# Two more output projections as plain fp32 products, and one weight split moved three slots later, in a fused linear-attention and ternary-MLP kernel

## The chip, the cores and the metric

The kernel runs on 1 core of one Trainium2 chip. The metric is the device time of one launch in microseconds (us), the median of several runs. The engines of the core are TensorE (PE in the profile), VectorE (DVE), ScalarE (ACT), GpSimd (POOL) and SyncE (SP), which here only issues DMAs. Each runs its own list of instructions in order; semaphores tie them together.

## The reference

Input `x` is 1024 tokens of 256 features. With 16 query heads, 4 key and value heads of 128 (four query heads share one key head), all in fp32:

```python
q, k, v = x @ Wq.T, x @ Wk.T, x @ Wv.T            # 16 x 128, 4 x 128, 4 x 128 columns
q, k = rope(q), rope(k)                           # q*cos + rotate_half(q)*sin
qf, kf = elu(q) + 1, elu(k) + 1
# causal linear attention, token by token:
state += kf[:, None] * v[None, :];  z += kf
out = (qf @ state) / (qf . z + 1e-6)
x1 = layernorm(x + out @ Wo.T)
g  = silu(x1 @ t(w1).T) * (x1 @ t(w3).T)          # t(): ternary weights, -s, 0 or +s
y  = layernorm(x1 + g @ t(w2).T)
```

The change touches `out @ Wo.T`, the output projection, alone; what it computes is the same.

## The kernel before, in words

**Tiling.** The tokens are cut into 4 pairs of two chunks of 128. For each pair there are 4 groups (one key head with its 4 query heads). One *slot* is one (pair, group, chunk): slot n is pair n // 8, group (n % 8) // 2, chunk n % 2, 32 slots in all. In slot n TensorE computes the scores (L515 in pair 0, L532 later), then some projections of later work (`items`), then the output projection of slot n - 2, then turns (transposes) the attention rows of slot n - 1 (L572), and attends (L551, L553, L557). Each engine has a function `slot(n)` that writes its share of a slot; their order in the code is the order on the engine.

**Units.** The projected and rotated tensors are counted in units: unit 5p is the keys of pair p, units 5p+1 to 5p+4 its four query groups. A unit goes through TensorE `project` (L451), ScalarE `swap_halves` (two copies `by_sin<-ps`), GpSimd `times_sin` (L1540) and VectorE `times_cos` (L1069), VectorE `rotated` (L1076, the sum of the two), ScalarE `exps` (L844), VectorE `feature` (L1087). Units share two buffers and their banks of PSUM, so `project(u)` waits until `times_cos(u - 1)` has read unit u - 1 (semaphore `v_cos`). In slot 5 the kernel projects the first half of unit 7, in slot 6 its second half, in slot 7 the first half of unit 8.

**Products.** Most matmuls are split products: each fp32 operand is a high part (fp32r, a copy by ScalarE) and a low part (the rest, a subtraction), and three fp32r products low x high, high x high, high x low are summed. For the output projection that takes `at_hi` (ScalarE, `split_attn`, L794), `at_lo` (VectorE, L1162), and split weights `wo_hi`, `wo_lo`: 4 heads x 3 = 12 matmuls of 128 x 256 a slot (L599). The output weight has four pieces, numbered 6 to 9, one for each group. `wo_hi` is a copy of ScalarE; `wo_lo` is a subtraction by GpSimd (`split_weight`, L1522) for 7, 8, 9 and by VectorE (L1059) for 6.

**Plain products.** In the first `PLAIN_OUT` = 2 slots (both chunks of group 0 in pair 0) the output projection is a plain fp32 product instead (`plain_out_project`, L581): 4 matmuls, with the turned attention copied in fp32 to `at_plain` (a part of `x_all`, free at that time) and the weight taken as it was loaded, `raw_piece(6)`. No `at_lo` is made.

**Order around the change.** `HIGH` is the order in which ScalarE makes the high parts, `BY_POOL` the order in which GpSimd makes low parts; a wait for one counts its place in them. Before, piece 7 is split in slot 2 by both. SyncE loads the first half of `x_all` (over `at_plain`), then `xt` and the rope tables of pair 2, after scores have been made `PLAIN_OUT` + 3 times.

Of the kernel before, what the change touches and what calls it, by code (L numbers as in the profile page):

```python
# [7 lines left out]
P = 128  # L8
# [41 lines left out]
def build(nc, x_seq, x_t, wk_t, w_in, wo_t, w1_t, w3_t, w13_t, w2_t, w2_rest, masks, tables, out):  # L50
    with ExitStack() as ctx:
# [61 lines left out]

        kft_first = x_all[:, CHUNKS // 2:, :]

        PLAIN_OUT = 2
        at_plain = x_all[:, 0:2, :].rearrange("p c d -> p (c d)")

        v1_odd = raw[:, 0:2 * GROUPS * VS].rearrange("p (c g d) -> p c g d", c=2, g=GROUPS)
# [30 lines left out]
        y_ps = ps[:, 7, :].rearrange("p (c d) -> p c d", c=2)  # L150
# [130 lines left out]
        def pgc(n):  # L281
            return n // 8, n % 8 // 2, n % 2
# [4 lines left out]

        K, Q0, Q1, Q2, V, Q3 = range(6)
        SLOT = {K: 0, Q0: 1, V: 2, Q1: 3, Q2: 4, Q3: 5, 6: 6, 7: 3, 8: 4, 9: 5}
        HIGH = [K, Q0, Q1, Q2, Q3, 7, 8, V, 9, 6]  # L290
        BY_POOL = [K, Q0, Q1, Q2, Q3, 7, 8, 9]
        BY_DVE = [V, 6]
        PIECE_OF_UNIT = [K, Q0, Q1, Q2, Q3]

        def raw_piece(i):
            s = SLOT[i]
            at = raw[:, s * PIECE:(s + 1) * PIECE] if s < 3 else raw_ffn[:, (s - 3) * PIECE:(s - 2) * PIECE]
            return at.rearrange("p (k n) -> p k n", k=KT if i < 6 else REP)
# [7 lines left out]
        def loaded(eng, i):  # L306
            if i == K:
                for k in range(KT):
                    eng.wait_ge(s_k[k], 16)
                return  # L310
            eng.wait_ge(s_w[SLOT[i]], 32 if i in (7, 8, 9) else 16)
# [41 lines left out]
        def _(sp):  # L353
# [26 lines left out]

            sp.wait_ge(p_sc, PLAIN_OUT + 3)
            sp.dma_start(x_all[:, early, :], x_src[:, early, :]).then_inc(s_x, 16)
# [33 lines left out]
        def _(pe):  # L416
# [157 lines left out]

            def plain_out_project(n):
                pe.wait_ge(a_at, n + 1)
                if n == 0:
                    loaded(pe, 6)
                wo = raw_piece(6)
                for h in range(REP):  # L580
                    nc.tensor.matmul(y_ps[:, n, :], at_plain[:, h * P:(h + 1) * P], wo[:, h, :],  # L581
                                     start=(h == 0 and n == 0), stop=False, skip_group_check=True)

            def out_project(n):
                pair, g, c = pgc(n)
                if n < PLAIN_OUT:
                    plain_out_project(n)
                    return
                pe.wait_ge(v_al, n + 1 - PLAIN_OUT)
                if g == 0 and c == 0 and pair:  # L590
                    pe.wait_ge(v_y, pair)
                if (pair == 0 and c == 0 and g) or n == 8:
                    wait_split(pe, 6 + g)
                for h in range(REP):
                    hh = g * REP + h
                    ah, al = attn_parts(n)
                    for m, (ap, wp) in enumerate([(al, wo_hi), (ah, wo_hi), (ah, wo_lo)]):

                        last = nc.tensor.matmul(y_ps[:, c, :], ap[:, h * P:(h + 1) * P], wp[:, hh, :],  # L599
                                                start=(hh == 0 and m == 0 and c == 0),  # L600
                                                stop=(hh == HEADS - 1 and m == 2), skip_group_check=True)
                if g == GROUPS - 1 and c:
                    last.then_inc(p_y, 1)
# [188 lines left out]
        def _(act):  # L792
# [10 lines left out]
            def split_weight(i):  # L803
                loaded(act, i)
                copy(split_piece(i)[0], raw_piece(i)).then_inc(a_w, 1)
# [127 lines left out]
            def slot(n):  # L933
                pair, j = divmod(n, 8)
                nxt = unit(pair + 1, 0)
                more = pair + 1 < PAIRS
                if n >= 2:
                    split_attn(n - 2)
                if j == 0 and pair:
                    exps(unit(pair, 2))  # L940
                if j == 2 and pair:
                    exps(unit(pair, 3))
                if j == 4:
                    exps(unit(pair, 4))
                if j == 5 and more:
                    exps(nxt)
                if j == 6 and more:
                    exps(nxt + 1)
                    if pair:
                        k_high(pair + 1)  # L950
                if 7 <= n < SLOTS - 1:
                    q_high(n + 1)
                if j == 0:
                    swap_halves(unit(pair, 3))
                if j == 0 and pair:
                    copy_v(2 * pair + 1)
                if n == 2:
                    split_x(1)
                    split_weight(7)
                    split_weight(8)  # L960
                if n == 3:
                    split_weight(V)
                    exps(3)
                    split_weight(9)
                if (n == 2) if pair == 0 else (j == 1):
                    swap_halves(unit(pair, 4))
                if j == 2 and more:
                    copy_v(2 * pair + 2)
                if j == 3 and more:
                    swap_halves(nxt)  # L970
                if j == 4 and more:
                    swap_halves(nxt + 1)
                if j == 6 and more:
                    swap_halves(nxt + 2)
                if n == 4:
                    split_weight(6)
                if n == 6:
                    k_high(1)
                if n == 10:
                    sum_weights()  # L980
                if j == 4 and pair == PAIRS - 1:
                    split_x1(pair - 1, at_ps)
                if j == 5 and 0 < pair < PAIRS - 1:
                    split_x1(pair - 1, misc_ps)
                if j in (6, 7) and more:
                    copy_k(2 * pair + j - 4, misc_ps)
                if j == 7 and pair + 2 < PAIRS:
                    split_x(pair + 2)
                if not more and j >= 2:
                    i = 2 * (j - 2)  # L990
                    tanh(i)
                    tanh(i + 1)
                    split_gate(i)
                    split_gate(i + 1)
                if n == 30:
                    normalise(0, 0)
                    normalise(0, 1)
# [520 lines left out]
        def _(pool):  # L1518
            def split_weight(i):
                hi, lo = split_piece(i)  # L1520
                pool.wait_ge(a_w, HIGH.index(i) + 1)
                nc.gpsimd.tensor_tensor(lo, raw_piece(i), hi.bitcast(F32), ALU.subtract).then_inc(g_w, 1)  # L1522
# [12 lines left out]
            def times_sin(u):  # L1535
                pair = u // UNITS
                pool.wait_ge(a_sh, u)
                pool.wait_ge(s_cs[pair % 2], 16 * (pair // 2 + 1))
                sin = cs[pair % 2][:, 1, :].unsqueeze(1).to_broadcast([P, REP, PT])
                nc.gpsimd.tensor_tensor(by_sin[u % 2][:, :, :], by_sin[u % 2][:, :, :], sin, ALU.mult).then_inc(g_sin, 1)  # L1540
# [35 lines left out]
            def slot(n):  # L1576
                pair, j = divmod(n, 8)
                nxt = unit(pair + 1, 0)
                more = pair + 1 < PAIRS
                if j == 3 and pair:  # L1580
                    power(pair - 1)
                if 7 <= n < SLOTS - 1:
                    q_low(n + 1)
                if (n == 1) if pair == 0 else (j == 0):
                    times_sin(unit(pair, 3))
                if n == 2:
                    split_weight(7)
                if (n == 2) if pair == 0 else (j == 1):
                    times_sin(unit(pair, 4))
                if n == 3:  # L1590
                    split_weight(8)
                if j == 3 and more:
                    times_sin(nxt)
                if n == 4:
                    split_weight(9)
                if j == 4 and more:
                    times_sin(nxt + 1)
                if j == 6 and more:
                    times_sin(nxt + 2)
                if n == 3:  # L1600
                    wait_split(pool, K)
                    wait_split(pool, Q0)
                    nc.gpsimd.memset(v1_odd[:, :, :, HD:VS], 1.0).then_inc(g_set, 1)
                if j == 6 and more:
                    k_low(pair + 1)
                if not more and j >= 2:
                    i = 2 * (j - 2)
                    gate_low(i)
                    gate_low(i + 1)
                if n == 29:  # L1610
                    power2(0)
# [64 lines left out]
```

## Time and profile before

| | us |
|---|---|
| median of 3 runs | 267.93 (267.88 to 268.22) |
| the profiled execution | 268.31 |
| its span (first to last instruction) | 266.5 |
| TensorE busy | 258.9 (97%) |
| VectorE busy | 210.4 (79%) |
| ScalarE busy | 146.7 (55%) |
| GpSimd busy | 131.9 (50%) |

The granted clock of TensorE is full from the start to about 262 us. Times in the rows are counted from the start of the span. A matmul's own row shows its latency (0.28 us for a 128 x 256 fp32r product), while 12 of them in a row take 1.44 us, since they overlap; in the chain of waits, where such rows are put together, the length of a row is the time that it adds. A plain fp32 matmul has two records, so L581 shows x8 for 4 matmuls.

### The profile page before, as it was taken

Reading aid. Unit: us, or ns where it says so; the run is one execution under the profiler, and the core shown is the slowest. Engines: PE = TensorE matmul, PEld = TensorE weight load, DVE = VectorE, ACT = ScalarE, POOL = GpSimd, SP = SyncE. Lnnn points to the kernel's source line nnn. Section 1 sums busy time; section 2 is a strip of 40 time slices with the busy share of each in tenths; the row PEclk is TensorE's granted clock in tenths of the full one; section 3 lists DMA queues with packets and bytes.
Section 4 is the critical chain, followed back from the end, with each engine's and each line's share of the span. In section 5 each row is a group of like instructions: output and inputs, shape, how many; then the busy total and the mean of one; then the engine's idle time right before and its main releaser. Section 6 shows DMA issues by size and latency. Waiting matters only on the chain.

```text
span 266.5 us, 5237 instructions
## 1 busy us (share of the span) xinstructions
PE 258.9 (97%) x1996; PEld 244.4 (92%) x1996; DVE 210.4 (79%) x390; ACT 146.7 (55%) x216; POOL 131.9 (50%) x89
## 2 busy tenths in 40 slices
PE   8999999989999999999999999999999999999992
PEld 7968888979999999999999999999999999999881
DVE  2876969998865979978949699899978859557565
ACT  4695777547454846392833554736264474434751
POOL 0896676704583264448525455194655416213452
PEclk9999999999999999999999999999999999999996
DMA  7944000503900010000000000000000000100102
GB/s 263 405 141 157 0 2 1 160 0 102 333 17 2 0 42 1 2 0 2 0 0 2 1 2 0 5 0 0 2 0 2 0 2 0 41 2 0 43 0 79
DMA packets 5796, 12.10 MB, mean 45 GB/s; under 512 B 546, under 2 KB 2572, under 8 KB 5772
## 3 DMA queue, kind: packets, MB, share of 16 engines
q1 hardware_dynamic: 5340, 11.12, 12.0%
q10 hardware_dynamic: 432, 0.66, 0.7%
q8 instruction: 16, 0.26, 0.4%
q14 instruction: 8, 0.07, 0.1%
HBM read 10.73 MB, written 1.05 MB: 44 GB/s over the span
## 4 chain that ended last, share of the span: by engine, by line
PE 93%; DVE 2%; ACT 2%; issue 1%; POOL 1%; POOLq 0%; ACTq 0%; DVEq 0%
PE ps L451 19%; PE ps L599 16%; PE ps L551 10%; PE ps L553 9%; PE ps L641 6%; PE ps L532 6%; PE ps L572 5%; PE ps L427 3%; PE ps L667 3%; PE ps L481 3%; PE ps L557 2%; PE ps L515 2%; PE ps L463 2%; PE ps L502 1%; PE ps L581 1%
## 5 line engine op out<-in xcount | busy, mean ns | idle before, releaser
L1540 POOL TENSOR_TENSOR by_sin<-by_sin,cos_sin 128x1024 f32<-128x1024 f32 x18 | 43.9, 2439 | 48.9 <-ACT by_sin L794 48.9
L794 ACT ACTIVATE by_sin<-ps 64x1024 f32<-64x1024 f32 (+1 forms) x40 | 39.1, 978 | 30.5 <-PE ps L451 29.6
L1545 POOL TENSOR_TENSOR q_lo<-qf,q_hi 128x512 fp32r<-128x512 f32 x24 | 36.2, 1510 | 30.0 <-ACT q_hi L794 30.0
L553 PE MATMUL ps<-state,qf 128*128 128x129 f32 x224 | 43.3, 275 | 0.0
L451 PE MATMUL ps<-xc_lo,w_hi 128*128 128x256 f32 x144 | 42.9, 298 | 0.0
L451 PE MATMUL ps<-xc_hi,w_lo 128*128 128x256 f32 x144 | 40.6, 282 | 0.0
L451 PE MATMUL ps<-xc_hi,w_hi 128*128 128x256 f32 x144 | 40.6, 282 | 0.0
L1069 DVE TENSOR_TENSOR by_cos<-ps,cos_sin 128x1024 f32<-128x1024 f32 x18 | 22.0, 1222 | 17.9 <-ACT by_sin L794 17.7
L553 PEld LDWEIGHTS ps<-state,qf 128*128 128x128 f32 x224 | 34.0, 192 | 0.0
L599 PE MATMUL ps<-wo_hi,at_lo 128*128 128x256 f32 x116 | 32.9, 284 | 1.0 <-DVE at_lo L1162 1.0
L599 PE MATMUL ps<-wo_lo,at_hi 128*128 128x256 f32 x116 | 32.7, 282 | 0.0
L599 PE MATMUL ps<-wo_hi,at_hi 128*128 128x256 f32 x116 | 32.6, 281 | 0.0
L1573 POOL TENSOR_TENSOR w_hi<-by_cos,w_hi 128x256 fp32r<-128x256 f32 x20 | 14.7, 743 | 34.1 <-ACT w_hi L794 34.1
L451 PEld LDWEIGHTS ps<-xc_lo,w_hi 128*128 128x128 f32 x144 | 27.3, 189 | 3.1 <-issue 2.1
L451 PEld LDWEIGHTS ps<-xc_hi,w_hi 128*128 128x128 f32 x144 | 27.3, 190 | 1.9 <-issue 1.1
L1076 DVE SCALAR_TENSOR_TENSOR by_cos<-by_cos,by_sin 128x1024 f32<-128x1024 f32 x18 | 27.0, 1502 | 1.8 <-POOL by_sin L1540 1.8
L844 ACT ACTIVATE qf<-by_cos,neg_one 128x1024 f32<-128x1024 f32 x15 | 17.3, 1152 | 19.5 <-PE ps L557 13.7
L451 PEld LDWEIGHTS ps<-xc_hi,w_lo 128*128 128x128 f32 x144 | 27.3, 190 | 0.0
L1162 DVE TENSOR_TENSOR at_lo<-ps,at_hi 128x512 fp32r<-128x512 f32 x29 | 19.8, 684 | 7.2 <-ACT at_hi L794 7.2
L794 ACT ACTIVATE at_hi<-ps 128x512 fp32r<-128x512 f32 x29 | 17.2, 592 | 14.9 <-PE ps L572 14.7
L551 PE MATMUL ps<-raw,probs 128*128 128x129 f32 x128 | 24.8, 275 | 0.0
L599 PEld LDWEIGHTS ps<-wo_hi,at_lo 128*128 128x128 f32 x116 | 21.8, 188 | 1.3 <-DVE at_lo L1162 1.2
(159 smaller groups left out, 669.4 us busy)
## 6 DMA issues: line engine op xcount, KB each, us to landing
raw_ffn<-wo_t SPq DMA_DIRECT2D x4, 512.0 KB, 3.3
raw_ffn<-w_t SPq DMA_DIRECT2D x3, 640.0 KB, 4.6
raw_ffn<-w_in SPq DMA_DIRECT2D x3, 512.0 KB, 7.7
xt<-x_t SPq DMA_DIRECT2D x4, 256.0 KB, 6.5
raw<-w_in SPq DMA_DIRECT2D x2, 512.0 KB, 6.1
x_all<-x_seq SPq DMA_DIRECT2D x2, 512.0 KB, 6.4
out<-x_all SPq DMA_DIRECT2D x7, 128.0 KB, 1.7
cos_sin<-tables SPq DMA_DIRECT2D x3, 256.0 KB, 4.5
```

The source lines that it names most:

```text
L451: last = nc.tensor.matmul(dst[:, h, :], wp[:, k, h * P:(h + 1) * P], xp[:, k, :], start=(k == 0 and m == 0), stop=(k == KT - 1 and m == 2))
L532: last = nc.tensor.matmul(score_ps, kp, qp, start=(m == 0), stop=(m == 2))
L551: last = nc.tensor.matmul(o, probs[:, h * P:(h + 1) * P], values, start=True, stop=chunk == 0)
L553: last = nc.tensor.matmul(o, qf[(GROUPS * pair + g) % 2][:, h, c * P:(c + 1) * P], state[:, g, 0:VW], start=False, stop=True)
L599: last = nc.tensor.matmul(y_ps[:, c, :], ap[:, h * P:(h + 1) * P], wp[:, hh, :], start=(hh == 0 and m == 0 and c == 0), stop=(hh == HEADS ...
L794: return nc.scalar.activation(out_ap, in_ap, ACT.Copy)
L844: nc.scalar.activation(dst, by_cos[u % 2][:, :, :], ACT.Exp, bias=neg_one[:, :]).then_inc(a_ex, 1)
L1069: nc.vector.tensor_tensor(by_cos[u % 2][:, :, :], unit_ps(u), table(pair, 0), ALU.mult).then_inc(v_cos, 1)
L1076: nc.vector.scalar_tensor_tensor(by_cos[u % 2][:, :, :].rearrange(flat), by_cos[u % 2][:, :, :].rearrange(flat), 1.0, by_sin[u % 2][:, :, ...
L1162: nc.vector.tensor_tensor(lo, at_ps, hi.bitcast(F32), ALU.subtract).then_inc(v_al, 1)
L1540: nc.gpsimd.tensor_tensor(by_sin[u % 2][:, :, :], by_sin[u % 2][:, :, :], sin, ALU.mult).then_inc(g_sin, 1)
L1545: nc.gpsimd.tensor_tensor(q_lo[n % 2][:, :, :], qf[(GROUPS * pair + g) % 2][:, :, c * P:(c + 1) * P], q_hi[n % 2][:, :, :].bitcast(F32), A ...
```

## The change

`PLAIN_OUT` goes from 2 to 4: the output projections of slots 2 and 3 (group 1, chunks 0 and 1 of pair 0), made in slots 4 and 5, become plain products with `raw_piece(7)`. Piece 7 is therefore first needed split in slot 12 (as the projection of slot 10); its split moves from slot 2 to slot 5 on ScalarE and on GpSimd, and 7 goes to the end of `HIGH` and `BY_POOL`. The index in `y_ps` becomes the chunk. SyncE's loads behind `PLAIN_OUT + 3` now follow the scores of slot 6 instead of slot 4. The two last parts of the diff but one belong to ScalarE's `slot(n)`, those behind them (from the removal under `n == 2` without `split_x`) to GpSimd's.

```diff
-        PLAIN_OUT = 2
+        PLAIN_OUT = 4
...
-        HIGH = [K, Q0, Q1, Q2, Q3, 7, 8, V, 9, 6]
-        BY_POOL = [K, Q0, Q1, Q2, Q3, 7, 8, 9]
+        HIGH = [K, Q0, Q1, Q2, Q3, 8, V, 9, 6, 7]
+        BY_POOL = [K, Q0, Q1, Q2, Q3, 8, 9, 7]
...
             def plain_out_project(n):
                 pe.wait_ge(a_at, n + 1)
-                if n == 0:
-                    loaded(pe, 6)
-                wo = raw_piece(6)
+                _, g, c = pgc(n)
+                if c == 0:
+                    loaded(pe, 6 + g)
+                wo = raw_piece(6 + g)
                 for h in range(REP):
-                    nc.tensor.matmul(y_ps[:, n, :], at_plain[:, h * P:(h + 1) * P], wo[:, h, :],
+                    nc.tensor.matmul(y_ps[:, c, :], at_plain[:, h * P:(h + 1) * P], wo[:, h, :],
                                      start=(h == 0 and n == 0), stop=False, skip_group_check=True)
...
-                if (pair == 0 and c == 0 and g) or n == 8:
+                if c == 0 and PLAIN_OUT <= n < PLAIN_OUT + 8:
                     wait_split(pe, 6 + g)
...
                 if n == 2:
                     split_x(1)
-                    split_weight(7)
                     split_weight(8)
...
                 if n == 4:
                     split_weight(6)
+                if n == 5:
+                    split_weight(7)
...
-                if n == 2:
-                    split_weight(7)
                 if (n == 2) if pair == 0 else (j == 1):
                     times_sin(unit(pair, 4))
...
                 if j == 4 and more:
                     times_sin(nxt + 1)
+                if n == 5:
+                    split_weight(7)
                 if j == 6 and more:
                     times_sin(nxt + 2)
```

GpSimd in slots 1 to 6, before. The `by_sin` rows are `times_sin` of units 3, 4, 5, 6 and 7, the `wo_lo` rows the splits of pieces 7, 8 and 9:

```order
L1540 TENSOR_TENSOR by_sin1<-by_sin1,cos_sin0 128x1024
L1522 TENSOR_TENSOR wo_lo<-raw_ffn,wo_hi 128x1024
L1540 TENSOR_TENSOR by_sin0<-by_sin0,cos_sin0 128x1024
L1522 TENSOR_TENSOR wo_lo<-raw_ffn,wo_hi 128x1024
L1540 TENSOR_TENSOR by_sin1<-by_sin1,cos_sin1 128x1024
L1603 MEMSET raw 128x8x2
L1522 TENSOR_TENSOR wo_lo<-raw_ffn,wo_hi 128x1024
L1540 TENSOR_TENSOR by_sin0<-by_sin0,cos_sin1 128x1024
L1540 TENSOR_TENSOR by_sin1<-by_sin1,cos_sin1 128x1024
```

The same stretch of GpSimd after the change, where the `wo_lo` rows are pieces 8, 9 and 7:

```order
L1542 TENSOR_TENSOR by_sin1<-by_sin1,cos_sin0 128x1024
L1542 TENSOR_TENSOR by_sin0<-by_sin0,cos_sin0 128x1024
L1524 TENSOR_TENSOR wo_lo<-raw_ffn,wo_hi 128x1024
L1542 TENSOR_TENSOR by_sin1<-by_sin1,cos_sin1 128x1024
L1605 MEMSET raw 128x8x2
L1524 TENSOR_TENSOR wo_lo<-raw_ffn,wo_hi 128x1024
L1542 TENSOR_TENSOR by_sin0<-by_sin0,cos_sin1 128x1024
L1524 TENSOR_TENSOR wo_lo<-raw_ffn,wo_hi 128x1024
L1542 TENSOR_TENSOR by_sin1<-by_sin1,cos_sin1 128x1024
```

A weight split has gone from between the products with sine of units 3 and 4 to between those of units 6 and 7.

VectorE before, from `rotated(5)`, the last row of slot 4, through slot 5 to the start of slot 6. `den` to `attn` is the division of the attention by its denominator, `probs` the masked scores, the `kft` row `feature(5)`, the row behind it `rotated(6)`:

```order
L1076 SCALAR_TENSOR_TENSOR by_cos1<-by_cos1,by_sin1 128x1024
L1162 TENSOR_TENSOR at_lo<-ps,at_hi 128x512
L1146 TENSOR_SCALAR den<-ps 128x4
L1149 TENSOR_TENSOR state<-ps,state 128x129
L1151 RECIPROCAL rden<-den 128x4
L1156 TENSOR_TENSOR attn<-ps,rden 128x512
L1140 TENSOR_TENSOR probs<-ps,const 128x512
L1087 SCALAR_TENSOR_TENSOR kft<-kft,by_cos1 128x1024
L1076 SCALAR_TENSOR_TENSOR by_cos0<-by_cos0,by_sin0 128x1024
L1162 TENSOR_TENSOR at_lo<-ps,at_hi 128x512
```

VectorE after the change, the same stretch:

```order
L1078 SCALAR_TENSOR_TENSOR by_cos1<-by_cos1,by_sin1 128x1024
L1148 TENSOR_SCALAR den<-ps 128x4
L1151 TENSOR_TENSOR state<-ps,state 128x129
L1153 RECIPROCAL rden<-den 128x4
L1158 TENSOR_TENSOR attn<-ps,rden 128x512
L1142 TENSOR_TENSOR probs<-ps,const 128x512
L1089 SCALAR_TENSOR_TENSOR kft<-kft,by_cos1 128x1024
L1078 SCALAR_TENSOR_TENSOR by_cos0<-by_cos0,by_sin0 128x1024
L1164 TENSOR_TENSOR at_lo<-ps,at_hi 128x512
```

The `at_lo` of slot 3 is gone (so is that of slot 2, one slot earlier); that of slot 4, the last row, stays behind `rotated(6)`.

## Rows read from the trace of the kernel before

**Rows 1.** The page's first part: busy time, share of the span, instructions of each engine.
```profile
PE 258.9 (97%) x1996; PEld 244.4 (92%) x1996; DVE 210.4 (79%) x390; ACT 146.7 (55%) x216; POOL 131.9 (50%) x89
```

**Rows 2.** What TensorE waited for, whole span: us in total, times, longest.
```profile
PE ps L599 <- DVE at_lo L1162: 1.0, 1, 1.0
```

**Rows 3.** Chain that ended last, 28 to 75 us: start us, us, what, instructions.
```profile
33.58 1.73 PE ps L581 x8
...
54.78 1.71 PE ps L599 x12
...
58.93 0.86 PE ps L515 x2
59.79 1.42 PE ps L451 x12
61.21 1.44 PE ps L599 x12
...
64.64 0.86 PE ps L515 x2
65.50 1.42 PE ps L451 x12
```

**Rows 4.** Timeline of VectorE: start, us, engine, line, operation, out<-in, count, [idle before <-releaser].
```profile
51.75 2.37 DVE L1076 SCALAR_TENSOR_TENSOR by_cos<-by_cos,by_sin 128x1024 f32<-128x1024 f32 x1
54.05 0.68 DVE L1162 TENSOR_TENSOR at_lo<-ps,at_hi 128x512 fp32r<-128x512 f32 x1
...
56.31 1.22 DVE L1087 SCALAR_TENSOR_TENSOR kft<-kft,by_cos 128x1024 f32<-128x1024 f32 x1
57.45 1.22 DVE L1076 SCALAR_TENSOR_TENSOR by_cos<-by_cos,by_sin 128x1024 f32<-128x1024 f32 x1
58.58 0.69 DVE L1162 TENSOR_TENSOR at_lo<-ps,at_hi 128x512 fp32r<-128x512 f32 x1
...
61.99 1.22 DVE L1059 TENSOR_TENSOR wo_lo<-raw_ffn,wo_hi 128x1024 fp32r<-128x1024 f32 x1
63.34 1.22 DVE L1069 TENSOR_TENSOR by_cos<-ps,cos_sin 128x1024 f32<-128x1024 f32 x1
```

**Rows 5.** Timeline of GpSimd, 8 to 78 us.
```profile
13.50 2.36 POOL L1522 TENSOR_TENSOR w_lo<-raw_ffn,w_hi 128x1024 fp32r<-128x1024 f32 x1
...
35.74 2.39 POOL L1540 TENSOR_TENSOR by_sin<-by_sin,cos_sin 128x1024 f32<-128x1024 f32 x1 [1.70 <-ACT by_sin L794]
...
50.65 2.39 POOL L1540 TENSOR_TENSOR by_sin<-by_sin,cos_sin 128x1024 f32<-128x1024 f32 x1 [1.37 <-ACT by_sin L794]
63.39 2.38 POOL L1540 TENSOR_TENSOR by_sin<-by_sin,cos_sin 128x1024 f32<-128x1024 f32 x1 [10.34 <-ACT by_sin L794]
```

**Rows 6.** Timeline of ScalarE, 22 to 78 us.
```profile
54.16 1.15 ACT L844 ACTIVATE kft<-by_cos,neg_one 128x1024 f32<-128x1024 f32 x1 [2.02 <-DVE by_cos L1076]
...
59.03 1.15 ACT L844 ACTIVATE qf<-by_cos,neg_one 128x1024 f32<-128x1024 f32 x1 [1.47 <-PE ps L557]
61.25 2.06 ACT L794 ACTIVATE by_sin<-ps 64x1024 f32<-64x1024 f32 x2 [1.07 <-PE ps L451]
...
69.32 0.62 ACT L794 ACTIVATE xc_hi<-xt 128x512 fp32r<-128x512 f32 x1
```

**Rows 7.** Timeline of VectorE, 166 to 186 us.
```profile
170.32 1.22 DVE L1087 SCALAR_TENSOR_TENSOR qf<-qf,by_cos 128x1024 f32<-128x1024 f32 x1
171.46 2.57 DVE L1236 SCALAR_TENSOR_TENSOR w_hi<-raw_ffn,scale,xt 128x1280 fp32r<-128x1280 f32 x1
...
179.64 2.55 DVE L1236 SCALAR_TENSOR_TENSOR w_hi<-raw_ffn,scale,raw 128x1280 fp32r<-128x1280 f32 x1
```

**Rows 8.** Timeline of GpSimd, 166 to 186 us.
```profile
171.40 1.28 POOL L1545 TENSOR_TENSOR q_lo<-qf,q_hi 128x512 fp32r<-128x512 f32 x1 [7.26 <-ACT q_hi L794]
...
178.60 2.25 POOL L1545 TENSOR_TENSOR q_lo<-qf,q_hi 128x512 fp32r<-128x512 f32 x1
```

**Rows 9.** DMA issues, 44 to 62 us: size and time to landing.
```profile
xt<-x_t SPq DMA_DIRECT2D x1, 256.0 KB, 4.3
```

## The prediction

> **What bounds the kernel now.** I began with the page's first part [rows 1]: TensorE is busy for 258.9 of 266.5 us, so a microsecond is won only where TensorE stands still or does less. Next, the list of TensorE's waits: behind the start-up one real wait is left, 1.0 us on `at_lo` of VectorE, once [rows 2]. The chain of waits in order of time shows where: in slot 5, before the split output projection of slot 3, whose twelve products begin at 54.78 [rows 3]. TensorE had ended its products at 53.77 (54.78 less the 1.01 of idle). From there on the chain is TensorE alone, without a gap, through slots 6 and 7 (58.93, 59.79, 61.21, 64.64, 65.50). So a delay of TensorE there goes into the end whole, and a gain too, unless another engine has less slack than the gain.
>
> Then the timelines of VectorE and GpSimd, beside each other, since the change moves work there. `rotated(5)` on VectorE takes 2.37 us, from 51.75 to 54.12 [rows 4], where the same instruction takes 1.22 at 57.45. GpSimd's product with sine ran from 50.65 to 53.04 [rows 5], and 54.12 is 1.08 after that: VectorE stood still while GpSimd worked. Late in the kernel it goes in both directions: GpSimd's subtraction at 178.60 takes 2.25 where the one at 171.40 takes 1.28 [rows 8]. I read this as a lock between the two for instructions that take both inputs from SBUF, held for a whole instruction. Instructions that read PSUM (`at_lo`, 0.68, `by_cos<-ps`) don't grow. The Trainium skill has the same in "SBUF — State Buffer", section "SBUF: two separate sides": an exclusive lock on a shared pair of ports, the one that starts first has it for the whole instruction. By that, the trace agrees: 53.04 + 1.08 = 54.12.
>
> **The change part by part.**
>
> *Plain products, slots 4 and 5.* Four plain matmuls add 1.73 us to the chain, twelve split ones 1.44 (the rows at 33.58 and 61.21) [rows 3]: +0.29 twice, **+0.58**, on TensorE and in full. The Trainium skill, in "FP8 and Floating Point Precision", section "TensorE Precision Notes", counts four passes for true fp32; by it and three single passes for a split product, an estimate would be 1.44 x 4/3 = 1.92, +0.96 for both; here the row of the same shape decides.
>
> *The wait in slot 5.* It goes, as `at_plain` is a copy of ScalarE that had long been there. Before, the projection ended at 54.78 + 1.71 = 56.49. Now: first products end at 53.77 + 0.29 = 54.06, plus 1.73 = 55.79. **TensorE is 0.70 ahead** (0.58 paid, 1.01 idle and 0.27 of refilling saved). What is late next is the division, which was behind `at_lo` on VectorE: without that 0.60 (54.05 to 54.65) `attn` is done at 55.20 and `probs` at 55.80, just in time. The scores of slot 6 start at 58.23, not 58.93.
>
> *Two `at_lo` less on VectorE, ScalarE's copies the same size.* The one in slot 4 lies in slack: what follows waits for ScalarE's `by_sin` and for GpSimd until 53.04. No more than the above.
>
> *SyncE.* The load of `x_all` and behind it `xt` of pair 2 and tables leave after the scores of slot 6, about 59.1 instead of 45.6. `xt` lands 4.3 us after its issue [rows 9], say by 65; its first reader starts at 69.32 [rows 6]. Hidden, with 4 us to spare; 0.
>
> *The split leaves slot 2.* On GpSimd it stood just ahead of the product with sine at 35.74, before which GpSimd had nothing to do for 1.70 us, waiting for ScalarE [rows 5]: 0 gained.
>
> *The split comes to slot 5.* On ScalarE the copy follows `exps(5)` at 54.16 [rows 6] and fills idle time until 56.3. On GpSimd nothing is waiting from 53.04 to 63.39 (10.34 idle, [rows 5]), so by GpSimd alone it is free: 2.36 us. But VectorE needs the lock just then. `feature(5)` runs from 55.71 (0.60 before its old start, 56.31) to 56.93, GpSimd asks at 56.35, and `rotated(6)` asks at 56.85. Who comes next is shown at 178.60: GpSimd had been waiting, VectorE's next instruction of the kind began at 179.64, directly after its last, and took 2.55 [rows 7, 8]. GpSimd was done at 180.85, and VectorE 1.34 later, at 182.19, which is what 1280 elements take at 1.08 us for 1024 (1.35). GpSimd went first. So the split runs from 56.93 to 59.2 (2.36 less 0.09 already spent), and `rotated(6)` ends at 59.2 + 1.08 = **60.28**, where it ended at 58.67.
>
> *What hangs on that: `at_lo` of slot 4.* It follows `rotated(6)`: done at 60.90. TensorE is ready for it at 61.21 - 0.70 = 60.51 and waits 0.4 us; with the refilling (54.73 to 56.49 is 1.75 from the end of `at_lo` to the end of the twelve) it ends at 62.65. It ended at 61.21 + 1.44 = 62.65 before. **The 0.70 is given back.**
>
> *And then slot 7.* In slot 6 VectorE does, behind `rotated(6)`: `at_lo`, division, mask, `feature(6)`, the split of piece 6 (start 61.99, that is 3.32 after the end of `rotated(6)`), `by_cos` of unit 7 [rows 4]. Before, the split of piece 6 ended at 63.21, just ahead of GpSimd's product with sine for unit 7 at 63.39. Now it starts at 60.28 + 3.33 = 63.61. ScalarE starts `exps(6)` at 60.32, ends at 61.47, swaps unit 7 until 63.55 (2.06, [rows 6]), and GpSimd starts at 63.62. Both want the lock that `feature(6)` holds until 63.70. If GpSimd gets it: the product with sine ends at 65.95 (+2.25), the split of piece 6 at 67.03, `by_cos` of unit 7 at 68.17 (0.08 overlap, 1.22). TensorE wants to project unit 8 at 65.50 and needs that `by_cos`. Its twelve products then end at 68.17 + 1.75 = 69.92; before, 65.50 + 1.42 = 66.92. **+3.0 us**. Nothing behind makes it more: GpSimd's low part of the keys then ends at 69.3 and that of q at 70.6 (2.3 and 1.3 more), and the scores of slot 8, which read them, come at about 74. Nothing wins it back, as the chain is TensorE's alone.
>
> **The sum.** -0.70, +0.70, +3.00 = +3.0 us. On the profiled execution (span 266.5, time 268.31) that is 271.3; the median is 0.38 lower than that execution, so 267.93 + 3.0 = **270.9**.
>
> **The rivals.**
>
> *VectorE first in slot 6.* The starts that I get, 63.61 and 63.62, are a tie. For GpSimd: at 171.40 it started 0.06 before VectorE's next (171.46), went undelayed (1.28), and VectorE's took 2.57 [rows 7, 8]. Against: here VectorE may be first by a hair, which a rule of first come would settle its way. Then the split of piece 6 ends at 64.83, `by_cos` at 65.98, the products at 67.73: +0.8 against 66.92. Time 268.7.
>
> *VectorE keeps the lock in slot 5*, for `rotated(6)` directly behind `feature(5)`. Then `rotated(6)` ends at 58.07, the split runs from there to 60.35, `feature(6)` begins at about 60.3, nobody is in the way, and the gain stands: 267.93 - 0.70 = 267.2, the case that ends on the other side. 178.60 speaks against it.
>
> *Only the gain is lost*, since in slot 6 `feature(6)` or its successors slip in early enough: 267.9. It needs `by_cos` of unit 7 by about 65.5, 0.5 earlier than in the better order of the tie.
>
> *More than that*: the load of `xt` is late by over 4 us, or the loads of the MLP weights, which wait for the split of piece 6 and so leave at about 67 instead of 63.3, reach a reader; above 271.6.
>
> **How the numbers follow.** GpSimd first twice, 270.9: 0.45. First in slot 5 only, 268.7: 0.30. VectorE first in slot 5, 267.2: 0.11. Only the gain lost, 267.9: 0.07. Above 271.6 or anything else: 0.07. The range from 268.0 to 271.6 takes in the first two with half of what lies between. A measurement of this kernel tells 0.2% (0.54 us) from no change: faster 0.11, same 0.07, slower 0.82 (the first two and the last).
>
> **What would show each step.** The plain product (L581 before) on the chain twice more with 1.73; no wait on `at_lo` before it in slot 5. On GpSimd a `wo_lo` row at 56.35 of about 2.9 us; on VectorE `rotated(6)` with about 3.4 us (56.85 to 60.28) instead of 1.22: if it has 1.22, the step on slot 5 is wrong. In slot 6 the row of `wo_lo` on VectorE with 3.4 us and TensorE idle for some 2.7 us before L451 in slot 7, released by `by_cos` L1069: if that row has 1.22 and the idle time is 0.5, the rival holds. The prediction is wrong altogether if the lock doesn't cover the split of piece 7 (GpSimd's row at 2.36, VectorE's unchanged), or if later slots have slack that I don't see in the chain.

## The result, and the profile after

The changed kernel takes 268.98 us (median of 20 runs), the kernel before 268.00 in the same comparison (20 runs): a ratio of 1.0034, 95% interval 1.0024 to 1.0044, so 0.6 to 1.2 us **slower**. The direction was forecast, the size was not: 3.0 us were forecast, under 1 came. The profiled execution has a span of 266.8 us against 266.5.

These 0.3 us of the two spans hide an accident of the start: the first products took 8.27 us in the trace before (from 4.45) and 7.87 in this one (from 4.41), and everything behind is 0.45 earlier. That the change has no part in it is shown by two traces of one and the same kernel (experiments 8 and 10 below), whose scores of slot 4 start at 44.62 and at 44.07. So I compare a distance inside the trace, from the scores of slot 4 to those of slot 8. Before:

```profile
44.60 1.02 PE L515 MATMUL ps<-qf,x_all 128*128 128x512 f32 x2
...
70.99 0.48 PE L532 MATMUL ps<-q_hi,kt_lo 128*128 128x512 f32 x1
```

and after (timeline of TensorE: start, us, engine, line, operation):

```profile
44.15 1.02 PE L515 MATMUL ps<-qf,x_all 128*128 128x512 f32 x2
...
71.31 0.48 PE L532 MATMUL ps<-q_hi,kt_lo 128*128 128x512 f32 x1
```

That is 26.39 us before and 27.16 after: +0.77, within the interval. Whatever the change does, it does in these four slots.

TensorE's list of waits, whose one real wait was [rows 2], now has two, beside the start-up and two waits in the MLP (0.4 us together) that both kernels have:

```profile
PE ps L451 <- DVE by_cos L1071: 0.6, 1, 0.6
...
PE ps L600 <- DVE at_lo L1164: 0.4, 1, 0.4
```

The chain that ended last, where TensorE alone stood in [rows 3] from 54.78 on:

```profile
56.47 3.29 DVE by_cos L1078
59.76 0.60 DVE at_lo L1164
...
63.17 1.13 DVE wo_lo L1061
64.30 1.15 DVE by_cos L1071
...
65.58 1.66 PE ps L451 x12
67.24 1.44 PE ps L600 x12
```

From 50.2 to 65.5 it now runs mostly over VectorE. The large piece is the 3.29 us of `rotated(6)`; the last one, behind the split of piece 6 (L1061), is `by_cos` of unit 7, on which the projection at 65.58 waits. That projection and the output projection take 1.66 and 1.44 us here, where they took 1.42 and 1.44. In these traces twelve products in a row take 0.15 to 0.27 us more when they begin right behind a result of another engine (1.57, 1.66 and 1.71); this is the refilling of the prediction. VectorE's timeline, which answers to [rows 4]:

```profile
51.30 2.36 DVE L1078 SCALAR_TENSOR_TENSOR by_cos<-by_cos,by_sin 128x1024 f32<-128x1024 f32 x1
...
54.05 0.69 DVE L1158 TENSOR_TENSOR attn<-ps,rden 128x512 f32<-128x512 f32 x1
...
55.26 1.22 DVE L1089 SCALAR_TENSOR_TENSOR kft<-kft,by_cos 128x1024 f32<-128x1024 f32 x1
56.39 3.37 DVE L1078 SCALAR_TENSOR_TENSOR by_cos<-by_cos,by_sin 128x1024 f32<-128x1024 f32 x1
59.68 0.68 DVE L1164 TENSOR_TENSOR at_lo<-ps,at_hi 128x512 fp32r<-128x512 f32 x1
...
63.08 1.22 DVE L1061 TENSOR_TENSOR wo_lo<-raw_ffn,wo_hi 128x1024 fp32r<-128x1024 f32 x1
64.22 1.22 DVE L1071 TENSOR_TENSOR by_cos<-ps,cos_sin 128x1024 f32<-128x1024 f32 x1
```

GpSimd's and ScalarE's, which answer to [rows 5, 6]:

```profile
50.20 2.38 POOL L1542 TENSOR_TENSOR by_sin<-by_sin,cos_sin 128x1024 f32<-128x1024 f32 x1 [1.39 <-ACT by_sin L795]
55.87 2.81 POOL L1524 TENSOR_TENSOR wo_lo<-raw_ffn,wo_hi 128x1024 fp32r<-128x1024 f32 x1 [3.29 <-ACT wo_hi L795]
63.10 3.43 POOL L1542 TENSOR_TENSOR by_sin<-by_sin,cos_sin 128x1024 f32<-128x1024 f32 x1 [4.42 <-ACT by_sin L795]
```

```profile
54.75 1.04 ACT L795 ACTIVATE wo_hi<-raw_ffn 128x1024 fp32r<-128x1024 f32 x1
...
59.80 1.15 ACT L845 ACTIVATE qf<-by_cos,neg_one 128x1024 f32<-128x1024 f32 x1 [3.39 <-DVE by_cos L1078]
60.97 2.06 ACT L795 ACTIVATE by_sin<-ps 64x1024 f32<-64x1024 f32 x2
```

In slot 5 everything is as in the prediction, 0.45 earlier: `at_lo` is gone behind `rotated(5)` (51.30 + 2.36), `attn` comes at 54.05 instead of the 54.65 that it would have with it, the split of piece 7 starts on GpSimd at 55.87, while `feature(5)` (55.26) holds the lock, goes next, and `rotated(6)` takes **3.37 us** instead of 1.22. In slot 6 VectorE's split of piece 6 starts at **63.08** and GpSimd's product with sine at **63.10**. VectorE went first: 1.22 against 3.43.

### The profile page after: what moved, and what is told of

It is laid out like the page before. It is cut to its first block, busy times and chain, and to the rows that moved or that the text cites. A ratio compares the mean times of both kernels' runs of the same rounds, so it can differ in the third digit from the quotient of the medians.

```text
span 266.8 us, 5220 instructions
## 1 busy us (share of the span) xinstructions
PE 259.3 (97%) x1988; PEld 244.1 (91%) x1988; DVE 213.7 (80%) x388; ACT 146.7 (55%) x216; POOL 131.8 (49%) x89
## 4 chain that ended last, share of the span: by engine, by line
PE 89%; DVE 6%; issue 2%; ACT 2%; POOL 1%; POOLq 0%; DVEq 0%; ACTq 0%
PE ps L451 18%; PE ps L600 15%; PE ps L551 10%; PE ps L553 9%; PE ps L642 6%; PE ps L532 6%; PE ps L572 5%; PE ps L427 3%; PE ps L668 3%; PE ps L481 3%; DVE by_cos L1078 2%; PE ps L557 2%; PE ps L463 2%; PE ps L515 2%; PE ps L582 1%
## 5 line engine op out<-in xcount | busy, mean ns | idle before, releaser
L1542 POOL TENSOR_TENSOR by_sin<-by_sin,cos_sin 128x1024 f32<-128x1024 f32 x18 | 44.9, 2497 | 46.9 <-ACT by_sin L795 46.9
L1547 POOL TENSOR_TENSOR q_lo<-qf,q_hi 128x512 fp32r<-128x512 f32 x24 | 35.2, 1465 | 29.6 <-ACT q_hi L795 29.6
L451 PE MATMUL ps<-xc_lo,w_hi 128*128 128x256 f32 x144 | 42.8, 297 | 0.6 <-DVE by_cos L1071 0.6
L451 PE MATMUL ps<-xc_hi,w_lo 128*128 128x256 f32 x144 | 40.6, 282 | 0.0
L451 PE MATMUL ps<-xc_hi,w_hi 128*128 128x256 f32 x144 | 40.6, 282 | 0.0
L1078 DVE SCALAR_TENSOR_TENSOR by_cos<-by_cos,by_sin 128x1024 f32<-128x1024 f32 x18 | 30.0, 1665 | 1.8 <-POOL by_sin L1542 1.8
L600 PE MATMUL ps<-wo_hi,at_lo 128*128 128x256 f32 x108 | 30.7, 284 | 0.4 <-DVE at_lo L1164 0.4
L451 PEld LDWEIGHTS ps<-xc_lo,w_hi 128*128 128x128 f32 x144 | 27.3, 189 | 4.1 <-issue 3.0
L600 PE MATMUL ps<-wo_lo,at_hi 128*128 128x256 f32 x108 | 30.5, 282 | 0.0
L600 PE MATMUL ps<-wo_hi,at_hi 128*128 128x256 f32 x108 | 30.3, 281 | 0.0
L451 PEld LDWEIGHTS ps<-xc_hi,w_hi 128*128 128x128 f32 x144 | 27.3, 189 | 1.9 <-issue 1.1
L451 PEld LDWEIGHTS ps<-xc_hi,w_lo 128*128 128x128 f32 x144 | 27.3, 190 | 0.0
L551 PE MATMUL ps<-raw,probs 128*128 128x129 f32 x128 | 24.8, 275 | 0.0
L1164 DVE TENSOR_TENSOR at_lo<-ps,at_hi 128x512 fp32r<-128x512 f32 x27 | 18.4, 683 | 6.4 <-ACT at_hi L795 6.3
L795 ACT ACTIVATE at_hi<-ps 128x512 fp32r<-128x512 f32 x27 | 16.0, 592 | 13.3 <-PE ps L572 13.0
L1158 DVE TENSOR_TENSOR attn<-ps,rden 128x512 f32<-128x512 f32 x32 | 22.1, 692 | 1.1
```

The lines of the kernel that those rows point to most:

```text
L451: last = nc.tensor.matmul(dst[:, h, :], wp[:, k, h * P:(h + 1) * P], xp[:, k, :], start=(k == 0 and m == 0), stop=(k == KT - 1 and m == 2))
L551: last = nc.tensor.matmul(o, probs[:, h * P:(h + 1) * P], values, start=True, stop=chunk == 0)
L795: return nc.scalar.activation(out_ap, in_ap, ACT.Copy)
L1078: nc.vector.scalar_tensor_tensor(by_cos[u % 2][:, :, :].rearrange(flat), by_cos[u % 2][:, :, :].rearrange(flat), 1.0, by_sin[u % 2][:, :, ...
L1158: nc.vector.tensor_tensor(attn[:, :].rearrange("p (b h d) -> p b h d", b=2, h=2), o_ps[:, :, :, 0:HD], rb, ALU.mult).then_inc(v_at, 1)
L1164: nc.vector.tensor_tensor(lo, at_ps, hi.bitcast(F32), ALU.subtract).then_inc(v_al, 1)
```

## The experiments

Each was timed against the kernel before on the same chip, in 5 rounds. The kernel before had medians of 267.87 to 268.04 us there. Beside the ratio stands the distance from the scores of slot 4 to those of slot 8, read as above from each trace.

| kernel | median, us | ratio to before (95%) | distance, us | against 26.39 |
|---|---|---|---|---|
| the change | 268.98 | 1.0034 (1.0024 to 1.0044) | 27.16 | +0.77 |
| 1. split of piece 7 back in slot 2 | 267.13 | 0.9976 (0.9963 to 0.9988) | 25.69 | -0.70 |
| 2. small instruction before the split of piece 6 | 270.88 | 1.0143 (1.0101 to 1.0184) | 29.41 | +3.02 |
| 3. copy of piece 7 before `exps(5)` | 267.53 | 0.9976 (0.9962 to 0.9989) | 25.69 | -0.70 |
| 4. split of piece 7 waits for `rotated(6)` | 267.42 | 0.9975 (0.9959 to 0.9992) | 25.69 | -0.70 |
| 5. `by_cos` of unit 7 before the split of piece 6 | 269.17 | 1.0046 (1.0028 to 1.0064) | 27.39 | +1.00 |
| 6. `at_lo` of slot 4 before `rotated(6)` | 268.55 | 1.0019 (1.0006 to 1.0033) | 26.58 | +0.19 |
| 7. kernel before, `PLAIN_OUT` = 3 | 267.88 | 1.0000 (0.9986 to 1.0013) | 26.36 | -0.03 |
| 8. kernel before, `at_lo` before `rotated(5)` | 266.99 | 0.9968 (0.9956 to 0.9981) | 25.59 | -0.80 |
| 9. kernel before, `rotated(5)` behind `attn` | 267.39 | 0.9973 (0.9959 to 0.9987) | 25.61 | -0.78 |
| 10. the kernel of 8 again | 266.94 | 0.9968 (0.9950 to 0.9986) | 25.60 | -0.79 |

**1. Is it the place of the split, or the plain products?** On the changed kernel:

```diff
-        HIGH = [K, Q0, Q1, Q2, Q3, 8, V, 9, 6, 7]
-        BY_POOL = [K, Q0, Q1, Q2, Q3, 8, 9, 7]
+        HIGH = [K, Q0, Q1, Q2, Q3, 7, 8, V, 9, 6]
+        BY_POOL = [K, Q0, Q1, Q2, Q3, 7, 8, 9]
...
                 if n == 2:
                     split_x(1)
+                    split_weight(7)
                     split_weight(8)
...
-                if n == 5:
-                    split_weight(7)
...
+                if n == 2:
+                    split_weight(7)
...
-                if n == 5:
-                    split_weight(7)
```

> The change's plain products stay (PLAIN_OUT = 4), only the split of piece 7 goes back to slot 2 on ScalarE and GpSimd, with the old HIGH and BY_POOL. Theory (the moved split holds the lock while VectorE needs it): no wait of TensorE in slots 5 to 7, rotated(6) back at 1.22 us, and the 0.70 us of the plain products stand: 0.7 us below the kernel before, about 267.3, and 1.6 us below the changed kernel. Rival (the plain products themselves cost more than the wait in slot 5, and the place of the split is harmless): within 0.2 us of the changed kernel, 268.8 to 269.1.

The plain products alone win 0.70 us, the term of the prediction to the hundredth, and no wait of TensorE is left in slots 4 to 8. In VectorE's timeline of this kernel `rotated(6)` has its 1.22 again:

```profile
55.29 1.22 DVE L1088 SCALAR_TENSOR_TENSOR kft<-kft,by_cos 128x1024 f32<-128x1024 f32 x1
56.42 1.22 DVE L1077 SCALAR_TENSOR_TENSOR by_cos<-by_cos,by_sin 128x1024 f32<-128x1024 f32 x1
```

So the moved split costs 0.77 + 0.70 = 1.47 us.

**2. Who gets the lock in slot 6?** One small instruction on VectorE, on the changed kernel:

```diff
                     if pair == 0:
                         feature(6)
+                        nc.vector.reciprocal(shift[:, :], neg_half[:, :])
                         split_weight(6)
                         times_cos(7)
```

> The changed kernel with one small VectorE instruction (a reciprocal of 128 x 2, about 0.15 us, of no use) between feature(6) and the split of piece 6 in slot 6. Theory (the two engines ask for the lock within 0.02 us, and the first to ask gets it): GpSimd's product with sine of unit 7 now goes first, the split of piece 6 takes 3.4 us instead of 1.22, TensorE waits about 2.7 us for by_cos of unit 7 in slot 7, and the time is 2.2 us above the changed kernel, about 271.2. Rival (VectorE wins such meetings whatever the order of asking, or keeps the lock over directly following instructions): at most 0.1 us above the changed kernel, about 269.0.

```profile
63.10 0.16 DVE L1414 RECIPROCAL shift<-neg_half 128x2 f32<-128x2 f32 x1
63.18 3.38 DVE L1061 TENSOR_TENSOR wo_lo<-raw_ffn,wo_hi 128x1024 fp32r<-128x1024 f32 x1
```

```profile
63.11 2.37 POOL L1543 TENSOR_TENSOR by_sin<-by_sin,cos_sin 128x1024 f32<-128x1024 f32 x1 [4.42 <-ACT by_sin L795]
```

VectorE's split of piece 6 now starts at 63.18, 0.07 behind GpSimd's 63.11 where it was 0.02 ahead, and takes 3.38 us; GpSimd's product takes 2.37, undelayed. An instruction that takes its 0.16 us while `feature(6)` and then GpSimd hold the lock moved the start of its successor by 0.10 and the end of the kernel by 1.9 us (268.98 to 270.88; by the distance 2.25, where 2.2 was expected). TensorE's wait:

```profile
PE ps L451 <- DVE by_cos L1071: 2.9, 1, 2.9
```

The distance is +3.02, and the forecast had worked out +3.0 for exactly this order; its 270.9 is the time of this kernel, 270.88. (The ratio, 1.0143, lies higher, as two of the six runs took 273.02 and 274.04.) The 20 runs of the changed kernel lie between 268.15 and 269.50, the 6 of this one at or above 270.60, so the times don't mix. One run of each kernel was traced; that the others have the same order is inferred from these times.

**3. and 4. The same split, at another moment.** First its trigger earlier (ScalarE's copy, from behind `exps(5)` to ahead of it), then later (a wait for `rotated(6)`, without removing any work), both on the changed kernel:

```diff
                 if n >= 2:
                     split_attn(n - 2)
+                if n == 5:
+                    split_weight(7)
...
-                if n == 5:
-                    split_weight(7)
```

> The changed kernel with ScalarE's copy of piece 7 moved from behind exps(5) to ahead of it in slot 5, in time in which ScalarE idles, so that GpSimd asks for the lock at about 53.1 us instead of 56. Theory: the split runs from the end of rotated(5), about 54.1, to about 56.4, in which VectorE mostly does the division and the mask, that read PSUM; feature(5) is held for some 0.6 us, rotated(6) ends at about 58.6 instead of 60.3, no wait of TensorE is left, and the gain of 0.7 us against the kernel before stands: 267.3. Rival (2.3 us of GpSimd's time anywhere in slot 5 cost VectorE as much): 269.0.

```diff
                 if n == 5:
+                    pool.wait_ge(v_ro, 7)
                     split_weight(7)
```

> The changed kernel with one wait more on GpSimd: the split of piece 7 waits for the end of rotated(6) on VectorE. No work is removed, and GpSimd starts its split about 1.8 us later. Theory (the split costs only since it asks for the lock between feature(5) and rotated(6)): rotated(6) back at 1.22 us, the split at about 2.4 us beside at_lo, division and mask, no wait of TensorE in slots 5 to 7, and 1.6 us below the changed kernel, about 267.3. Rival (2.3 us more of GpSimd in this stretch collide with feature(6) or the split of piece 6 just as well): 268.3 or more.

Timelines of GpSimd and VectorE with the earlier copy:

```profile
53.28 3.18 POOL L1524 TENSOR_TENSOR wo_lo<-raw_ffn,wo_hi 128x1024 fp32r<-128x1024 f32 x1
```

```profile
55.83 1.71 DVE L1089 SCALAR_TENSOR_TENSOR kft<-kft,by_cos 128x1024 f32<-128x1024 f32 x1
57.47 1.21 DVE L1078 SCALAR_TENSOR_TENSOR by_cos<-by_cos,by_sin 128x1024 f32<-128x1024 f32 x1
```

GpSimd asks at 53.28, while `rotated(5)` has the lock, gets it, and only `feature(5)` is held, by 0.5 us. With the wait, the split takes 2.40 beside instructions that read PSUM:

```profile
57.80 2.40 POOL L1524 TENSOR_TENSOR wo_lo<-raw_ffn,wo_hi 128x1024 fp32r<-128x1024 f32 x1 [5.10 <-DVE by_cos L1078]
```

```profile
56.50 1.22 DVE L1078 SCALAR_TENSOR_TENSOR by_cos<-by_cos,by_sin 128x1024 f32<-128x1024 f32 x1
```

In both no wait of TensorE is left and the distance is 25.69, as with the split in slot 2. GpSimd does the same work within the same slots as in the changed kernel; only the moment at which it asks differs. That rules out that the 2.4 us of the split, anywhere in this stretch, cost TensorE time by themselves.

**5. Is the rest only the order of `by_cos` and the split of piece 6?**

```diff
                         feature(6)
-                        split_weight(6)
                         times_cos(7)
+                        split_weight(6)
```

> The changed kernel with by_cos of unit 7 and the split of piece 6 in the other order on VectorE in slot 6. Theory (whoever asks first has the lock): by_cos of unit 7, which reads PSUM, ends at about 64.3 us of the changed kernel's trace, so the 0.6 us wait in slot 7 goes; but the split of piece 6 now asks at 64.2, a microsecond after GpSimd's product with sine, is held until 65.5 and ends at 66.6, and at_lo of slot 5 behind it ends at 67.2. TensorE waits 0.8 us for that instead, and its output projection in slot 7 ends at 68.9 where it ended at 68.7: 0.2 us above the changed kernel, about 269.2. Rival (the 0.8 us are only a matter of by_cos standing behind the split): 0.8 us below the changed kernel, 268.2.

```profile
65.03 2.34 DVE L1061 TENSOR_TENSOR wo_lo<-raw_ffn,wo_hi 128x1024 fp32r<-128x1024 f32 x1
67.29 0.68 DVE L1164 TENSOR_TENSOR at_lo<-ps,at_hi 128x512 fp32r<-128x512 f32 x1
```

```profile
63.91 2.38 POOL L1542 TENSOR_TENSOR by_sin<-by_sin,cos_sin 128x1024 f32<-128x1024 f32 x1 [4.42 <-ACT by_sin L795]
```

GpSimd asked at 63.91 (this trace is 0.8 later than the changed kernel's), VectorE's split at 65.03; it was held to 2.34 us, and `at_lo` of slot 5 behind it was late instead: two waits of TensorE on `at_lo`, 1.2 us together, the longer 0.8. The order of two instructions inside VectorE does not help, as the lock has to be had for one of them all the same.

**6. The wait of 0.4 us in slot 6.**

```diff
-                if n >= 2 + PLAIN_OUT:
+                if n >= 2 + PLAIN_OUT and n != 6:
                     split_attn(n - 2)
...
                         feature(nxt)
+                        if pair == 0:
+                            split_attn(4)
                         rotated(nxt + 1)
```

> The changed kernel with at_lo of slot 4 ahead of rotated(6) on VectorE, into time in which rotated(6) stands still for GpSimd's split. Theory: rotated(6) ends where it did (3.4 us less the 0.6 of at_lo), the 0.4 us wait in slot 6 and its refilling go, all of VectorE behind it is 0.6 earlier, the split of piece 6 asks clearly before GpSimd's product with sine and keeps 1.22 us, and by_cos of unit 7 is still late by about 0.5 us: 0.7 us below the changed kernel, about 268.2, and within 0.2 of the kernel before. Rival (rotated(6) is made later by at_lo): no change against the changed kernel, 269.0.

```profile
57.31 0.69 DVE L1164 TENSOR_TENSOR at_lo<-ps,at_hi 128x512 fp32r<-128x512 f32 x1
57.92 2.71 DVE L1078 SCALAR_TENSOR_TENSOR by_cos<-by_cos,by_sin 128x1024 f32<-128x1024 f32 x1
...
63.36 1.22 DVE L1061 TENSOR_TENSOR wo_lo<-raw_ffn,wo_hi 128x1024 fp32r<-128x1024 f32 x1
```

`at_lo` fits into the time in which `rotated(6)` stands still (2.71 where it was 3.37; it ends 15.61 us behind the start of the scores of slot 4 in both kernels), and VectorE's split of piece 6 starts at 63.36, 0.61 ahead of GpSimd's product with sine (63.97). The wait in slot 6 is gone, 0.6 us on `by_cos` in slot 7 stay. By the distance it is 0.58 below the changed kernel, where 0.7 was expected; the median is 0.4 below. That is somewhat less than expected, and the kernel stays 0.19 above the kernel before.

**7. What do the plain products pay one by one?** On the kernel before, with `plain_out_project` choosing the weight piece by the group, as in the change:

```diff
-        PLAIN_OUT = 2
+        PLAIN_OUT = 3
...
-                if (pair == 0 and c == 0 and g) or n == 8:
+                if (pair == 0 and c == 0 and g) or n in (3, 8):
```

> The kernel before with PLAIN_OUT = 3: only the projection of slot 2 becomes a plain product too, that of slot 3 stays split, and the split of piece 7 stays in slot 2. Theory (in slot 4 the plain product pays 0.29 us on TensorE, and wins nothing, as the wait in slot 5 is set by at_lo of slot 3 behind rotated(5)): the wait in slot 5 shrinks from 1.0 to 0.7 us, its end stays at 54.7, and the time is that of the kernel before, within 0.1 us. Rival (VectorE without the at_lo of slot 4 gets to slot 5 earlier): 0.3 to 0.6 us below the kernel before.

```profile
PE ps L600 <- DVE at_lo L1163: 0.7, 1, 0.7
```

The wait on `at_lo` in slot 5 went from 1.0 to 0.7, and the time stays (1.0000). The plain product of slot 2 wins nothing and is paid out of the wait; all of the gain comes from that of slot 3.

**8. to 10. A version without any of it.** The wait of [rows 2] stood behind an instruction of VectorE that was itself standing still. On the kernel before:

```diff
-                if n >= 2 + PLAIN_OUT:
+                if n >= 2 + PLAIN_OUT and n != 5:
                     split_attn(n - 2)
...
                     if pair == 0:
+                        split_attn(3)
                         rotated(nxt)
```

> The kernel before (PLAIN_OUT = 2, split of piece 7 in slot 2) with only the at_lo of slot 3 moved on VectorE from behind rotated(5) to ahead of it, into time in which rotated(5) stands still for GpSimd anyway. Theory (the wait in slot 5 is one of order on VectorE, not of the kind of product): the wait of 1.0 us and 0.27 of refilling go, nothing is paid on TensorE, and the time is 1.1 to 1.3 us below the kernel before, about 266.8, below the plain products too. Rival (rotated(5) ends later by the 0.6 of at_lo, and attn with it, so that TensorE waits for attn instead): 0.6 us below at most, 267.4 or more.

```profile
52.19 0.69 DVE L1162 TENSOR_TENSOR at_lo<-ps,at_hi 128x512 fp32r<-128x512 f32 x1 [0.34 <-ACT at_hi L794]
52.80 1.34 DVE L1076 SCALAR_TENSOR_TENSOR by_cos<-by_cos,by_sin 128x1024 f32<-128x1024 f32 x1
```

`at_lo` runs while `rotated(5)` would have waited, and `rotated(5)` ends at 54.14, where it ended at 54.12. TensorE's wait is gone and no product is dearer. It is the lowest median of the study (its interval overlaps those of experiments 1, 3 and 4), with one of the smallest edits. But 0.80 was won, not 1.1 to 1.3: the rival was half right. In this kernel's chain, `attn` is what TensorE meets next, and its turning takes 0.66 us where it adds 0.44 in the kernel before; the first two matmuls behind `probs` (L551) take 0.43 where they took 0.23:

```profile
54.53 0.70 DVE attn L1156
...
55.27 0.66 PE ps L572 x4
55.93 0.43 PE ps L551 x2
```

In experiment 9 `rotated(5)` moves further back; experiment 10 is the kernel of 8 once more, beside it. The edit of 9, on the kernel before:

```diff
                 if n:
                     normalise(n - 1)
+                if n == 5:
+                    rotated(5)
                 mask(n)
...
                     if more:
                         times_cos(nxt + 1)
-                    if pair == 0:
-                        rotated(nxt)
```

> The kernel before (PLAIN_OUT = 2, split of piece 7 in slot 2) with rotated(5) moved on VectorE behind at_lo of slot 3 and the division (attn) of slot 4, and still ahead of the mask of slot 5. Theory: rotated(5) can't have the lock before 53.0 us anyway; at_lo ends at about 52.9 and attn at 54.0, both before TensorE wants them (53.8 for at_lo with nothing lost, 55.2 for attn), rotated(5) ends at 55.1, probs at 55.7, just when TensorE attends. The distance from the scores of slot 4 to those of slot 8, 26.39 us in the kernel before, becomes 25.1 to 25.2, and the time is 1.2 us below the kernel before, 266.7. Rival (exps(5) and feature(5) behind the later rotated(5) are needed sooner than I count): a new wait, a distance of 25.6 or more, 267.1 or more.

> The same kernel as in the run with at_lo of slot 3 ahead of rotated(5), beside the one with rotated(5) further back, on one chip. Both theories: the distance from the scores of slot 4 to those of slot 8 is 25.59 us again, 0.80 less than in the kernel before, and the time 0.8 us below it, about 267.1.

The chain of experiment 9:

```profile
54.98 0.61 DVE probs L1140
...
55.64 0.49 PE ps L551 x2
...
57.91 0.86 PE ps L515 x2
...
64.48 1.57 PE ps L451 x12
```

The expectation of experiment 9 failed: 25.61, the rival's number, no better than the simple order (25.60 in experiment 10). The chain and the timelines show that TensorE twice comes just when VectorE is done. `probs` of slot 5 is done at 55.58 and TensorE attends from 55.64; from there to the scores of slot 6, at 57.91, it needs 2.27 us where it needs 2.01 in [rows 3] (56.92 to 58.93, the first being 54.78 + 1.71 plus the 0.44 of turning). In slot 7 the twelve products of L451 take 1.57 instead of 1.42. The list of waits of TensorE's matmuls names neither; that of its weight loads (PEld) names the first:

```profile
PEld ps L551 <- DVE probs L1140: 0.3, 1, 0.3
```

For the second, VectorE's timeline gives the likely reason, and it is the one that the rival had named. `feature(5)` stands still for 0.61 us, until `exps(5)` of ScalarE is done behind the later `rotated(5)`; so `by_cos` of unit 7 ends at 64.23, just ahead of the projection that needs it:

```profile
56.20 1.23 DVE L1087 SCALAR_TENSOR_TENSOR kft<-kft,by_cos 128x1024 f32<-128x1024 f32 x1 [0.61 <-ACT kft L844]
...
63.01 1.22 DVE L1069 TENSOR_TENSOR by_cos<-ps,cos_sin 128x1024 f32<-128x1024 f32 x1
```

The two together, 0.26 + 0.15, are most of what separates 25.61 from the 25.1 to 25.2 expected. How much earlier `probs` and `by_cos` have to be for that to vanish stays open; no run tried it.

## Why the prediction was wrong, step by step

- **Plain products +0.58 on TensorE, the wait in slot 5 gone, 0.70 ahead:** right. The split back in slot 2 leaves 0.70 by the distance, and the three kernels in which TensorE has no wait in slots 4 to 8 with four plain products (experiments 1, 3 and 4) all do. An estimate from the four passes that the Trainium skill gives for true fp32 ("FP8 and Floating Point Precision", "TensorE Precision Notes") would have left 0.32.
- **The `at_lo` dropped in slot 4 in slack, SyncE's loads hidden, the freed place in slot 2 worth nothing:** right; up to the start of `rotated(5)` (51.75 in [rows 4], 51.30 after) the two traces differ by the 0.45 of the start alone (the plain product at 33.58 in [rows 3] stands at 33.13 after), no wait on a load appears in slots 4 to 8 (`xt` is issued at 59.10, its reader starts at 69.64), and `PLAIN_OUT` = 3 shows the first by itself.
- **The split delays `rotated(6)` to 3.4 us:** right, 3.37, its end at 59.76 where 60.28 - 0.45 = 59.83 was worked out. **The 0.70 given back in slot 6:** right, a wait of 0.4 us on `at_lo`.
- **"If GpSimd gets it" in slot 6:** this is the step that failed. I had two starts, 63.61 and 63.62, called them a tie, and took GpSimd as the likelier winner (0.45 to 0.30), since it had won at 171.40 with 0.06 us of lead. The measured starts are 63.08 (VectorE) and 63.10 (GpSimd), 0.02 us apart where 0.01 was worked out, and VectorE won. That the difference came out so near is in part luck, since both starts came 0.08 us earlier than worked out. The row at 171.40 was no evidence for a tie, only for an order: with 0.06 or 0.07 us of lead (experiment 2) GpSimd has the lock next, with 0.02 us behind it has not. "First to start has it" is also how the Trainium skill puts it ("SBUF — State Buffer", "SBUF: two separate sides"). The two runs agree with it. Taken at its word on my own numbers, 0.01 us in favour of VectorE, it gives the rival's 268.7. But the trace before has a row, overlooked in the forecast, that doesn't agree at such small distances. In slot 8, where neither engine held the lock, GpSimd's low part of q starts first, by 0.02 us, and still VectorE goes undelayed (1.22), while GpSimd takes 2.37 where one of the same kind and size at 171.40 takes 1.28:

```profile
73.08 2.37 POOL L1545 TENSOR_TENSOR q_lo<-qf,q_hi 128x512 fp32r<-128x512 f32 x1 [2.73 <-ACT q_hi L794]
```

```profile
73.10 1.22 DVE L1087 SCALAR_TENSOR_TENSOR qf<-qf,by_cos 128x1024 f32<-128x1024 f32 x1
```

So the measured rows say this much: within 0.02 us the meeting went to VectorE on either side of zero, and from 0.05 us of lead on to GpSimd. Whether VectorE was first in slot 6, or would have had the lock at a true tie as well, they don't tell apart; both give 268.7.
- **The price of either order:** right both ways: 3.0 for GpSimd first (measured +3.02, in experiment 2), 0.8 for VectorE first (+0.77). The rival's 268.7 stands beside 268.98.
- **"The range takes in the first two":** it did (268.0 to 271.6 holds 268.98), but a forecast at one end of a tie, worth 2.2 us, could be no better than a toss between them. Two outcomes with nearly equal chances had to be told as such, or the lower one named by the order of the starts and by the row at 73.08.

## What to carry to other kernels

Idle time of GpSimd is not free time: ask, for each of its instructions, which VectorE instructions with two SBUF inputs stand next, and move the trigger, not the work. The same 2.4 us of GpSimd cost 1.5 us or nothing, depending on when they asked for the lock. Before making an operation cheaper or dropping it to end a wait, look at what its engine does just ahead: if that instruction is itself standing still, changing places with it can be free. In experiments 6 and 8 the one that stood still ended where it had ended before.

## What the runs showed that I had not expected

- How sharply the lock's order turns: 0.02 us of lead for VectorE in the one kernel and 0.07 us for GpSimd in the other, two starts recorded while VectorE's own `feature(6)` still held the lock, decide 2.25 us, and the times of the two kernels never overlap in 20 and 6 runs. In the traces of all these kernels there are 21 meetings of a VectorE instruction with two SBUF inputs and one of GpSimd whose starts are at most 0.07 us apart. In the 8 with at most 0.02 us VectorE went first, in the 13 with GpSimd 0.05 to 0.07 us ahead GpSimd did.
- How exactly the delays add: three different edits that leave TensorE no wait there (experiments 1, 3 and 4) give the same distance, 25.69 us, while the medians of these kernels lie 0.4 us apart (267.13 to 267.53). For changes under 1 us a distance between two fixed points of the trace tells more than the medians.
- TensorE stood still for 2.86 us in experiment 2, and its granted clock stayed full through it and behind it (1.00 in each of the stretches 60 to 64.5, 64.5 to 67.5, 67.5 to 70 and 70 to 75 us).
- A meeting that comes out just in time still costs TensorE 0.15 to 0.26 us of refilling (experiment 9).
